# Joint attention: one minimum and one exponential over the four banks of a half in place of four each

## The chip, the cores and the metric

The kernel runs on one core of one Trainium2 chip, in one launch. Times are device microseconds of that core, the median of several executions. The core's engines are TensorE (PE, matmuls and transposes), VectorE (DVE), ScalarE (ACT), GpSimd (POOL) and SyncE (SP, which issues most DMAs). Each runs its own list of instructions in order and waits on semaphores for the others.

## The reference

Images (8 x 3 x 96 x 96) are cut into 36 patches each and embedded, texts (8 x 128 tokens) go through four layers of a small encoder with banded attention; both are joined to 164 rows of width 192 per batch. What the change touches is the attention over the joined rows that follows, with 12 heads of 16:

```python
h = jnp.concatenate([h, _L0_txt_ref(...)], axis=1)          # 8 x 164 x 192
h = h + _L0_attn_ref(_layernorm(h, axis=-1), ...)
h = h + _L0_ffn_ref(_layernorm(h, axis=-1), ...)
...
dots = jnp.einsum('bhnd,bhmd->bhnm', q, k) / jnp.sqrt(jnp.float32(D))
attn = jax.nn.softmax(dots, axis=-1)
out = jnp.einsum('bhnm,bhmd->bhnd', attn, v)
```

Everything is float32.

## The kernel before

The work is done in pairs of batches (`PAIRS` = 4). Sixteen text steps (4 layers x 4 pairs) come first, then the joint stage from about 390 us on, which is written out without loops. Each engine's block is a hand-written order; there is no scheduler.

In the joint stage each batch `b` (0 to 7) passes through the same steps, with the heads as 3 groups `l` (`JR`) of 4 rows `r` (`R`). Keys are held negated and scaled, so the largest score is the smallest number, and the exponential has the scale -1.

1. `j_scores(b, half)` (PE, L1574): the 164 queries go in two halves of 82 (`NH`). For each half 12 matmuls (164 columns each) fill the four banks of `banks_s`: bank `r` gets its three heads, 3 x 164 = 492 columns (`JR * N`) of its 512.
2. `j_lowest(b, ...)` (DVE, L1075): the minimum over the 164 keys of each query and head, one instruction per bank, 82 x 492 to 82 x 3, into `jlow[half]` (the trace shows it as `ps`, whose memory it uses). Four per half, eight per batch.
3. `j_turn_lowest(b)` (PE, L1583) turns the minima of both halves, and `j_queries_with_lowest(b)` (DVE, L1084) adds them to the queries (`pT` in the trace) as a 17th row.
4. `j_turned_scores(b, half)` (PE, L1595): the scores again, keys by queries, with the minimum taken off in the matmul, into the same four banks.
5. `j_prob(b, ...)` (ACT, L696): the exponential, one instruction per bank, 82 x 492, into `jpT` (`mask` in the trace). Four per half, eight per batch.
6. `j_weigh(b)` (PE, L1607), turning back (L1614), normalising (DVE, L1091 and L1095, `jatt`), transposing (L1532), the copy `jaT` (ACT, L712), the projection (L1625, L1631), norm (`jn`, L1167) and the MLP (L1643 up, GELU L734 on ACT, L1653 down) follow, for the pair before.

All banks of a half are free for the next step only when all four have been read. PE therefore waits for counts: `j_scores(b, 1)` for the fourth minimum of the first half (`j_max` at `nth(b, 3)` = 8b + 4), `j_turn_lowest(b)` for the eighth, `j_turned_scores(b, 1)` for the fourth exponential (`j_prob_s` at `nth(b, 3)`), and `j_weigh(b)` and `j_scores(b + 1, 0)` for the eighth. Between these steps PE's list has the projections, the MLP and the turning of values of other pairs.

`j_even(p)` and `j_odd(p)` are the lists for batches 2p and 2p + 1 on each engine. In `j_even` of ACT the copy `jaT` stands between the second and the third exponential of the first half; in the last `j_odd` the norm of DVE and a last copy of ACT stand in the middle of a four in the same way.

Of the kernel before, what the change touches and what calls it, by code (L numbers as in the profile page):

```python
# [25 lines left out]
ALU = mybir.AluOpType  # L26
ACT = mybir.ActivationFunctionType
AX_X = mybir.AxisListType.X

B, T, D, H, HD, L, FF = 8, 128, 192, 12, 16, 4, 768  # L30
IMG_SIDE, PATCH, CH = 96, 16, 3
NI = (IMG_SIDE // PATCH) ** 2
N = NI + T
NH = N // 2
# [3 lines left out]
R, PADH = 4, 32  # L38
# [9 lines left out]
STRIP = 32  # L48
# [13 lines left out]
JR, JC = 3, 6  # L62
JT = 8

def program(nc, a_, out):
    ctx = ExitStack()
    with ctx:
# [3 lines left out]
        def sem(name):  # L71
            return ctx.enter_context(nc.semaphore(name))
# [98 lines left out]
        jlow = [p_[:].rearrange("p r t -> p (r t)")[0:NH, 0:JR * 128].rearrange("p (l c) -> p l c", l=JR) for p_ in ps[0:2]]  # L171
        jpT = mask[:].rearrange("p s u t -> p (s u t)")[0:NH, 0:2 * H * N].rearrange("p (k h t) -> p k h t", k=2, h=H)
# [16 lines left out]
        banks_s = ctx.enter_context(nc.psum_tensor("banks_s", [128, 4, 512], F32))  # L189
        banks_m = ctx.enter_context(nc.psum_tensor("banks_m", [128, 4, 512], F32))  # L190
        bank = [banks_s[:, i, :] for i in range(4)] + [banks_m[:, i, :] for i in range(4)]
# [87 lines left out]
        def both(s, n):  # L279
# [15 lines left out]
        j_score, j_max, j_low_ps, j_qa, j_turned, j_prob_s, j_pv = (sem(f"j_{n}") for n in (  # L295
            "score", "lowest", "lowest_turned", "queries_with_lowest", "turned_score", "prob", "pv"))
# [6 lines left out]
        def half_of(b, h):  # L303

            return 2 * b + h + 1
# [222 lines left out]
        def _(act):  # L528
            a = nc.scalar
# [137 lines left out]
            def j_queries_and_values(n, half, at):  # L667
                act.wait_ge(j_qv_ps, 2 * n + half + 1)
                if n >= 2 and half == 0:
                    act.wait_ge(j_turned, 4 * n - 4)  # L670
                    act.wait_ge(j_v_ps, 3 * n - 3)
                a.activation(jqv[n % 2].rearrange("p u (t c) -> p u t c", c=H)[:, :, :, JC * half:JC * half + JC],
                             bank[at][:, 0:JR * N].rearrange("p (u t c) -> p u t c", u=2, c=JC), ACT.Copy).then_inc(j_qv, 1)
# [13 lines left out]
                to = jva[n % 2][:].rearrange("p u k l r d -> p (u k l) r d")[:, 4 * third_:4 * third_ + 4, :, 0:HD]  # L687
                a.activation(to, bank[at][0:NH, :].rearrange("p (i r d) -> p i r d", i=4, r=R)[:, :, :, HD:STRIP], ACT.Copy).then_inc(j_va, 1)

            def j_prob(b, *tiles):  # L690
                for i in tiles:
                    r, half = i % 4, i // 4
                    act.wait_ge(j_turned, half_of(b, half))
                    if b:
                        act.wait_ge(j_pv, b)
                    a.activation(jpT[:, half, JR * r:JR * r + JR, :], bank[r][0:NH, 0:JR * N].rearrange("p (l t) -> p l t", l=JR),  # L696
                                 ACT.Exp, scale=-1.0).then_inc(j_prob_s, 1)

            def j_weighed(b):
                u = b % 2  # L700
                act.wait_ge(j_pv, b + 1)
                if b >= 2:
                    act.wait_ge(j_ob, third(b // 2 - 1, 2))
                src = bank[0 if b == B - 1 else 4][:, 0:JR * N].rearrange("p (l t) -> p l t", l=JR)
                a.activation(jot[:, :, T + u * NI:T + (u + 1) * NI], src[:, :, 0:NI], ACT.Copy)
                a.activation(jot[:, :, u * (T + IP):u * (T + IP) + T], src[:, :, NI:N], ACT.Copy).then_inc(j_ot, 1)

            def j_transposed_attention(q):
                act.wait_ge(j_aT_ps, q + 1)
                if q:  # L710
                    act.wait_ge(j_wo_ps, 2 * q)
                a.activation(jaT[0:KD], banks_m[0:KD, 1:3, 0:PT], ACT.Copy).then_inc(j_aT, 1)  # L712
# [24 lines left out]
            def j_even(p):  # L737
                b = 2 * p
                n = p + 1 if p < LAST else None
                j_weighed(b - 1)  # L740
                if n:
                    j_queries_and_values(n, 0, 7)
                j_prob(b, 0, 1)
                j_transposed_attention(p - 1)
                j_prob(b, 2, 3)
                if n:
                    j_queries_and_values(n, 1, 4)
                j_prob(b, 4, 5, 6, 7)
                if p == 1:
                    j_values(n, 0, 5)  # L750
                elif not n:
                    j_values(LAST, 1, 5)
                    j_values(LAST, 2, 4)

            def j_odd(p):
                b = 2 * p + 1
                n = p + 1 if p < LAST else None
                j_weighed(b - 1)
                if n:
                    j_keys(n, 0, 5)  # L760
                for i in range(4):
                    j_gelu_of(p - 1, i)
                a.activation(table[:, 0:1], ones_row[0:1, 0:1], ACT.Exp)
                if n:
                    j_values(n, 1 if p == 1 else 0, 6)
                j_prob(b, 0, 1, 2, 3)
                if n:
                    j_keys(n, 1, 5)
                    if p == 1:
                        j_values(n, 2, 4)  # L770
                    j_prob(b, 4, 5, 6, 7)
                else:
                    j_prob(b, 4, 5)
                    j_last_transposed_attention(0)
                    j_prob(b, 6, 7)

            j_queries_and_values(0, 0, 2)
            j_queries_and_values(0, 1, 3)
# [4 lines left out]
            j_values(0, 1, 5)  # L783
            j_values(0, 2, 4)
            h1T_copy(STEPS - 1, False)
            j_prob(0, 0, 1, 2, 3)
            j_prob(0, 4, 5, 6, 7)
            gelu(STEPS - 1, 1)
            gelu(STEPS - 1, 0)
            gelu(STEPS - 1, 2)  # L790
# [3 lines left out]
            j_queries_and_values(1, 1, 7)  # L794
            j_keys(1, 0, 6)
            j_keys(1, 1, 5)
            j_prob(1, 0, 1, 2, 3)
            j_values(1, 0, 4)
            j_values(1, 1, 7)
            j_prob(1, 4, 5, 6, 7)  # L800
            j_values(1, 2, 7)
            for p in range(1, PAIRS):
                j_even(p)
# [10 lines left out]
        def _(dve):  # L814
            v = nc.vector
# [16 lines left out]
            for t_ in (hT, aT, jaT, jx1T):  # L832
                i = v.memset(t_[KD:KD + 1, :, :], 1.0)
# [135 lines left out]
            def second_sum(y):  # L969
                dve.wait_ge(s_down, y + 1)  # L970
                dve.wait_ge(s_h1b, y + 1)
                residual(1, y, down_at(y), h1b[:])
# [90 lines left out]
                step(s, False)  # L1063
            step(STEPS - 1, False, last=True)

            def j_lowest(b, *tiles):
                if b == 0:
                    dve.wait_ge(j_zero, 1)
                else:
                    dve.wait_ge(j_low_ps, b)  # L1070
                for i in tiles:
                    r, half = i % 4, i // 4
                    dve.wait_ge(j_score, half_of(b, half))
                    s_ = bank[r][0:NH, 0:JR * N].rearrange("p (l t) -> p l t", l=JR)
                    v.tensor_reduce(jlow[half][:, :, STRIP * r + HD], s_, AX_X, ALU.min).then_inc(j_max, 1)  # L1075

            def j_queries_with_lowest(b):

# [110 lines left out]
            x_stats(1)  # L1189
            x_apply(1)  # L1190
            first_sum(STEPS - 1)
            j_lowest(0, 0, 1, 2, 3)
            first_norm(STEPS - 1, False)
            j_lowest(0, 4, 5, 6, 7)
            j_queries_with_lowest(0)
            second_sum(STEPS - 2)
            stats(1, STEPS - 2)
            xT_copy(1, 5)
            second_norm(STEPS - 2)
            j_lowest(1, 0, 1, 2, 3)  # L1200
            x_stats(2)
            j_lowest(1, 4, 5, 6, 7)
            j_queries_with_lowest(1)
            x_apply(2)
            xT_copy(2, 4)

            def j_even(p):
                b, q, z = 2 * p, p - 1, p - 2
                j_lowest(b, 0, 1, 2, 3)
                if p == 1:  # L1210
                    second_sum(STEPS - 1)
                    stats(1, STEPS - 1)
                if p == 2:
                    xT_copy(3, 5)
                if z >= 0 and p < LAST:
                    j_sum_words(z)
                j_lowest(b, 4, 5, 6, 7)
                j_normalise(q, 0)
                j_queries_with_lowest(b)
                j_normalise(q, 1)  # L1220
                j_normalise(q, 2)
                if p == LAST:
                    j_sum_words(z)
                if p == 1:
                    second_norm(STEPS - 1)
                if z >= 0:
                    j_sum_image(z)
                j_first_sum(q)

            def j_odd(p):  # L1230
                b, q = 2 * p + 1, p - 1
                if p < LAST:
                    j_lowest(b, 0, 1, 2, 3)
                    j_norm(q)
                else:
                    j_lowest(b, 0, 1)
                    j_norm(q)
                    j_lowest(b, 2, 3)
                j_x1T_copy(q)
                if p + 2 < PAIRS:  # L1240
                    x_stats(p + 2)
                j_lowest(b, 4, 5, 6, 7)
                j_queries_with_lowest(b)
                if p + 2 < PAIRS:
                    x_apply(p + 2)
                if p == LAST:
                    j_normalise(LAST, 0)
                    j_sum_words(LAST - 1)
                    j_last_first_sum(0)
                    j_last_norm(0)  # L1250
# [703 lines left out]
```

## Time and profile before

| | us |
|---|---|
| median of 3 runs | 576.15 |
| lowest, highest | 574.9, 576.37 |
| the profiled execution | 575.37 |
| its span, first to last instruction | 573.5 |
| PE busy | 545.4 |
| DVE busy | 355.7 |
| ACT busy | 331.5 |
| POOL busy | 176.6 |

The profile is of one execution. Busy time is the time in which an engine had an instruction in work; instructions of one engine may overlap in part, so the span of several in a row is less than the sum of their durations. Ends of matmuls are modelled. The granted clock of PE was 1.000 of full speed over the whole span. An engine's idle time is put down to the instruction that released it.

### The profile page before, as it was taken

What the parts mean: (1) busy time and instruction counts of PE and PEld (TensorE: products, weight loads), DVE (VectorE), ACT (ScalarE), POOL (GpSimd) and SP (SyncE); (2) the same over time, 40 slices, a digit from 0 to 9 for tenths busy, and PEclk for the clock granted to TensorE, in tenths of its full rate; (3) what the DMA queues carried; (4) which work ended last, traced back from release to release, by engine and by line L of the source; (5) the groups of instructions that cost most, each with busy time, mean ns of one, the idle gap of its engine ahead of it and who ended that gap; (6) DMA issues with size and microseconds to landing.
All of it is one profiled execution on the core that took longest, in us unless ns stands there. A gap on an engine that the chain in (4) does not pass through costs nothing.

```text
span 573.5 us, 16686 instructions
## 1 busy us (share of the span) xinstructions
PE 545.4 (95%) x6447; PEld 464.4 (81%) x6447; DVE 355.7 (62%) x912; ACT 331.5 (58%) x656; POOL 176.6 (31%) x239
## 2 busy tenths in 40 slices
PE   6789999999999999999999999989999999999897
PEld 5668888888898898888888987868677888877886
DVE  6657677676676686676766766855437615616431
ACT  1346776866767758768667677562543453353531
POOL 5724343443353344434434533430100100000000
PEclk9999999999999999999999999999999999999999
DMA  6971011002102002102002010000000000000000
GB/s 96 240 161 13 2 16 17 0 23 49 55 0 31 0 10 62 43 12 29 2 10 56 11 50 1 1 2 3 3 3 2 3 2 22 3 2 19 1 15 23
DMA packets 43260, 15.69 MB, mean 27 GB/s; under 512 B 30619, under 2 KB 42353, under 8 KB 43218
## 3 DMA queue, kind: packets, MB, share of 16 engines
q1 hardware_dynamic: 42834, 14.29, 11.5%
q0 software_dynamic: 384, 0.79, 0.9%
q8 instruction: 33, 0.54, 0.4%
q14 instruction: 9, 0.07, 0.0%
HBM read 14.06 MB, written 1.01 MB: 26 GB/s over the span
## 4 chain that ended last, share of the span: by engine, by line
PE 83%; DVE 5%; ACT 4%; issue 3%; SPq 2%; POOL 1%; DMA 0%; ACTq 0%; DVEq 0%
PE banks_m L1458 10%; PE banks_s L1358 7%; PE banks_m L1427 7%; PE banks_s L1349 6%; PE banks_m L1314 5%; PE banks_m L1332 4%; PE banks_m L1449 4%; PE banks_m L1376 4%; PE banks_m L1402 4%; PE banks_m L1643 4%; PE banks_m L1323 2%; PE banks_m L1293 2%; PE banks_s L1595 2%; PE banks_s L1574 2%; PE banks_m L1653 2%
## 5 line engine op out<-in xcount | busy, mean ns | idle before, releaser
L439 POOL TENSOR_TENSOR ps<-ps,mx 128x512 f32<-128x512 f32 x96 | 100.0, 1042 | 144.3 <-DVE mx L887 144.3
L884 DVE TENSOR_TENSOR ps<-banks_s,mask 128x512 f32<-128x512 f32 x96 | 65.6, 683 | 37.5 <-PE banks_s L1349 37.5
L596 ACT ACTIVATE pT<-banks_s 128x512 f32<-128x512 f32 x96 | 51.4, 585 | 39.7 <-PE banks_s L1358 39.7
L590 ACT ACTIVATE ps<-ps 128x512 f32<-128x512 f32 x96 | 59.4, 629 | 23.7 <-POOL ps L439 23.7
L1458 PE MATMUL banks_m<-w,f 128*128 128x192 f32 x384 | 69.5, 331 | 0.0
L887 DVE TENSOR_REDUCE mx<-ps 128x4 f32<-128x512 f32 x96 | 65.9, 686 | 3.3
L1458 PEld LDWEIGHTS banks_m<-w,f 128*128 128x128 f32 x384 | 61.6, 190 | 5.1 <-issue 5.1
L1075 DVE TENSOR_REDUCE ps<-banks_s 82x3 f32<-82x492 f32 x64 | 38.3, 658 | 33.2 <-PE banks_s L1574 33.2
L1358 PE MATMUL banks_s<-ident,ps 128*128 128x128 f32 x384 | 50.2, 273 | 1.5 <-ACT ps L590 1.5
L1358 PEld LDWEIGHTS banks_s<-ident,ps 128*128 128x128 f32 x384 | 44.1, 141 | 4.7 <-ACT ps L590 2.3
L696 ACT ACTIVATE mask<-banks_s 82x492 f32<-82x492 f32 x64 | 32.1, 574 | 24.9 <-PE banks_s L1595 24.9
L1427 PE MATMUL banks_m<-h1T,w 128*128 128x256 f32 x180 | 45.3, 387 | 0.7 <-ACT h1T L541 0.7
L1427 PEld LDWEIGHTS banks_m<-h1T,w 128*128 128x128 f32 x180 | 32.8, 189 | 9.6 <-issue 4.6
L585 ACT ACTIVATE f<-banks_m,b 128x256 f32<-128x256 f32 x96 | 38.3, 472 | 2.0 <-PE banks_m L1449 0.2
L1349 PE MATMUL banks_s<-k,q 32*128 32x256 f32 x384 | 36.5, 400 | 0.8 <-ACT pT L596 0.8
L508 POOL TENSOR_TENSOR jve<-jmv,eps 128x3 f32<-128x3 f32 (+2 forms) x5 | 1.0, 192 | 109.4 <-DVE jmv L1106 109.4
L1314 PE MATMUL banks_m<-hT,wqk 97*128 97x256 f32 (+1 forms) x128 | 30.5, 380 | 1.6 <-SPq L362 1.6
L1349 PEld LDWEIGHTS banks_s<-k,q 32*128 32x128 f32 x384 | 22.5, 184 | 10.0 <-issue 8.9
L1449 PE MATMUL banks_m<-h1T,w 64*128 64x256 f32 x180 | 27.6, 411 | 0.0
L1376 PEld LDWEIGHTS banks_m<-pT,va 128*32 128x32 f32 x768 | 20.4, 110 | 8.2 <-issue 8.1
L1314 PEld LDWEIGHTS banks_m<-hT,wqk 97*128 97x128 f32 (+1 forms) x128 | 23.0, 190 | 4.7 <-issue 2.1
L1376 PE MATMUL banks_m<-pT,va 128*32 128x128 f32 x768 | 24.3, 274 | 2.5 <-issue 2.5
(224 smaller groups left out, 1024.2 us busy)
## 6 DMA issues: line engine op xcount, KB each, us to landing
w<-in_w SPq DMA_DIRECT2D x4, 576.0 KB, 4.1
ln<-in_ln SPq DMA_DIRECT2D x8, 192.0 KB, 3.0
w<-in_w SPq DMA_DIRECT2D x4, 288.0 KB, 3.2
w<-in_w SPq DMA_DIRECT2D x12, 96.0 KB, 3.1
jw<-in_jw SPq DMA_DIRECT2D x2, 576.0 KB
hid<-in_patches SPq DMA_DIRECT2D x1, 864.0 KB
out<-jout SPq DMA_DIRECT2D x8, 96.0 KB
wqk<-in_wqkv SPq DMA_DIRECT2D x8, 72.0 KB
```

The costliest lines, as they stand in the source:

```text
L439: g.tensor_tensor(ps[i][:], ps[i][:], m, ALU.subtract).then_inc(s_centred, 1)
L590: a.activation(ps[i][:], ps[i][:], ACT.Exp, scale=SCALE).then_inc(s_prob, 1)
L596: a.activation(pT[i][:].rearrange("p r t -> p (r t)"), turned_bank(i), ACT.Copy).then_inc(s_pT, 1)
L884: v.tensor_tensor(ps[i][:].rearrange("p (u j) t -> p u j t", u=2), score_bank(i).rearrange("p (u j t) -> p u j t", u=2, j=2), m, ALU.add). ...
L887: v.tensor_reduce(mx[:, i, :], ps[i][:], AX_X, ALU.max).then_inc(s_max, 1)
L1314: i = t.matmul(TXT[2][:, j * 2 * T:(j + 1) * 2 * T], wqk[0:kdim(k), k, (0, 256)[j]:(0, 256)[j] + 128], hT[0:kdim(k), k, :], start=(k == 0) ...
L1349: m = t.matmul(score_bank(4 * g + r)[:, u * 2 * T:(u + 1) * 2 * T], q[rows_, u, :], k[rows_, u].rearrange("p j t -> p (j t)"), start=True, ...
L1358: m = t.transpose(turned_bank(i)[:, r * T:(r + 1) * T], ps[i][:, r, :], ident[:])
L1376: m = t.matmul(weighed[STRIP * r:STRIP * r + STRIP, i * T:(i + 1) * T], va[:, u, h, :], pT[i][:, r, :], start=True, stop=True)
L1427: t.matmul(up_at(y, m), w1[:, m * 128:(m + 1) * 128], h1T[:, 0, :], start=(m not in (2, 3)), stop=False)
L1449: i = t.matmul(up_at(y, m), w1[rows_, lo:lo + 128], h1T[rows_, 1, :], start=False, stop=(m >= 2))
L1458: i = t.matmul(down_at(y)[:, u * D:(u + 1) * D], f[:, c, u * T:(u + 1) * T], w2[:, c, :], start=(c == 0), stop=(c == FC - 1))
```

## The change

`j_lowest(b, half, lo, hi)` and `j_prob(b, half, lo, hi)` now each issue one instruction over the banks `lo` to `hi` (all four unless given) in place of one a bank. The instruction adds `hi - lo` to the semaphore at its end, so the counts that PE waits for stay what they were. Its input is 82 partitions x 4 banks x 3 heads x 164 columns, 492 of every 512; the minimum writes 82 x 4 x 3 values, the exponential 1968 columns in one piece. Where something stood in the middle of a four, the four is split in two instructions over two banks each: three first halves (batches 2, 4 and 6) and the last half of batch 7 on ACT, the first half of batch 7 on DVE. The cores of the diff:

```diff
-            def j_prob(b, *tiles):
-                for i in tiles:
-                    r, half = i % 4, i // 4
-                    act.wait_ge(j_turned, half_of(b, half))
-                    if b:
-                        act.wait_ge(j_pv, b)
-                    a.activation(jpT[:, half, JR * r:JR * r + JR, :], bank[r][0:NH, 0:JR * N].rearrange("p (l t) -> p l t", l=JR),
-                                 ACT.Exp, scale=-1.0).then_inc(j_prob_s, 1)
+            def j_prob(b, half, lo=0, hi=R):
+                n = hi - lo
+                act.wait_ge(j_turned, half_of(b, half))
+                if b:
+                    act.wait_ge(j_pv, b)
+                a.activation(jpT[:, half, JR * lo:JR * hi, :].rearrange("p (r l) t -> p r l t", r=n),
+                             banks_s[0:NH, lo:hi, 0:JR * N].rearrange("p r (l t) -> p r l t", l=JR), ACT.Exp, scale=-1.0).then_inc(j_prob_s, n)
...
-            def j_lowest(b, *tiles):
+            def j_lowest(b, half, lo=0, hi=R):
                 if b == 0:
                     dve.wait_ge(j_zero, 1)
                 else:
                     dve.wait_ge(j_low_ps, b)
-                for i in tiles:
-                    r, half = i % 4, i // 4
-                    dve.wait_ge(j_score, half_of(b, half))
-                    s_ = bank[r][0:NH, 0:JR * N].rearrange("p (l t) -> p l t", l=JR)
-                    v.tensor_reduce(jlow[half][:, :, STRIP * r + HD], s_, AX_X, ALU.min).then_inc(j_max, 1)
+                n = hi - lo
+                dve.wait_ge(j_score, half_of(b, half))
+                s_ = banks_s[0:NH, lo:hi, 0:JR * N].rearrange("p r (l t) -> p r l t", l=JR)
+                to = jlow[half].rearrange("p l (r c) -> p r l c", r=R)[:, lo:hi, :, HD]
+                v.tensor_reduce(to, s_, AX_X, ALU.min).then_inc(j_max, n)
...
-                j_prob(b, 0, 1)
+                j_prob(b, 0, 0, 2)
                 j_transposed_attention(p - 1)
-                j_prob(b, 2, 3)
+                j_prob(b, 0, 2, 4)
...
-                j_prob(b, 4, 5, 6, 7)
+                j_prob(b, 1)
...
-                    j_lowest(b, 0, 1)
+                    j_lowest(b, 0, 0, 2)
                     j_norm(q)
-                    j_lowest(b, 2, 3)
+                    j_lowest(b, 0, 2, 4)
```

All other calls change as `j_prob(b, 1)` does. PE's list is the same as before.

DVE in the even stage of pair 1 (batch 2), before: the minima of both halves, with the sum and the statistics of the last text step between them, then the normalising (`jrden`, `jatt`) and the queries with the minima (`pT0`).

```order
L1075 TENSOR_REDUCE ps0<-banks_s 82x3 [waits j_score,j_lowest_turned]
L1075 TENSOR_REDUCE ps0<-banks_s 82x3 [waits j_score] x3
L914 TENSOR_TENSOR z2<-banks_m,h1b 128x384 [waits s_h1_with_bias,s_down_psum]
L920 BN_STATS st1<-z2 128x6 [waits s_z1]
L920 BN_STATS st1<-z2 128x6
L923 MEMSET tick 128x1 [waits s_stats1]
L925 BN_AGGR mv1<-st1 128x2 x2
L1075 TENSOR_REDUCE ps1<-banks_s 82x3 [waits j_score,j_lowest_turned]
L1075 TENSOR_REDUCE ps1<-banks_s 82x3 [waits j_score] x3
L1091 RECIPROCAL jrden<-banks_m 128x12 [waits j_ob]
```

The same place after:

```order
L1074 TENSOR_REDUCE ps0<-banks_s 82x4x3 [waits j_score,j_lowest_turned]
L913 TENSOR_TENSOR z2<-banks_m,h1b 128x384 [waits s_h1_with_bias,s_down_psum]
L919 BN_STATS st1<-z2 128x6 [waits s_z1]
L919 BN_STATS st1<-z2 128x6
L922 MEMSET tick 128x1 [waits s_stats1]
L924 BN_AGGR mv1<-st1 128x2 x2
L1074 TENSOR_REDUCE ps1<-banks_s 82x4x3 [waits j_score,j_lowest_turned]
L1090 RECIPROCAL jrden<-banks_m 128x12 [waits j_ob]
```

Nothing moved against anything else; two times four rows became two.

ACT in the same stage, before: the weighed values of batch 1 (`jot`), queries of the next pair (`hid`), and the exponentials (`mask`) with the copy `jaT` among them.

```order
L706 ACTIVATE jot<-banks_m 128x3x128
L672 ACTIVATE hid<-banks_m 128x82x6 [waits j_v_ps,j_turned_score,j_qv_ps]
L696 ACTIVATE mask<-banks_s 82x492 [waits j_pv,j_turned_score] x2
L712 ACTIVATE jaT<-banks_m 96x656 [waits j_aT_ps]
L696 ACTIVATE mask<-banks_s 82x492 [waits j_pv,j_turned_score] x2
L672 ACTIVATE hid<-banks_m 128x82x6 [waits j_qv_ps]
L696 ACTIVATE mask<-banks_s 82x492 [waits j_pv,j_turned_score] x4
```

The same place after:

```order
L705 ACTIVATE jot<-banks_m 128x3x128
L672 ACTIVATE hid<-banks_m 128x82x6 [waits j_v_ps,j_turned_score,j_qv_ps]
L695 ACTIVATE mask<-banks_s 82x984 [waits j_pv,j_turned_score]
L711 ACTIVATE jaT<-banks_m 96x656 [waits j_aT_ps]
L695 ACTIVATE mask<-banks_s 82x984 [waits j_pv,j_turned_score]
L672 ACTIVATE hid<-banks_m 128x82x6 [waits j_qv_ps]
L695 ACTIVATE mask<-banks_s 82x1968 [waits j_pv,j_turned_score]
```

The copy `jaT` keeps its place in the middle of the first half.

## Rows read from the trace of the kernel before

**Rows 1.** The page: span, busy time, chain that ended last.
```profile
span 573.5 us, 16686 instructions
PE 545.4 (95%) x6447; PEld 464.4 (81%) x6447; DVE 355.7 (62%) x912; ACT 331.5 (58%) x656; POOL 176.6 (31%) x239
PE 83%; DVE 5%; ACT 4%; issue 3%; SPq 2%; POOL 1%; DMA 0%; ACTq 0%; DVEq 0%
```

**Rows 2.** The page's groups: busy us, mean ns of one | idle before, releaser.
```profile
L887 DVE TENSOR_REDUCE mx<-ps 128x4 f32<-128x512 f32 x96 | 65.9, 686 | 3.3
L1075 DVE TENSOR_REDUCE ps<-banks_s 82x3 f32<-82x492 f32 x64 | 38.3, 658 | 33.2 <-PE banks_s L1574 33.2
L696 ACT ACTIVATE mask<-banks_s 82x492 f32<-82x492 f32 x64 | 32.1, 574 | 24.9 <-PE banks_s L1595 24.9
```

**Rows 3.** PE's waits, 390 us to the end: us in total, times, longest.
```profile
PE banks_s L1595 <- ACT mask L696: 2.2, 4, 1.0
...
PE banks_m L1532 <- DVE jn L1167: 0.7, 2, 0.5
PE banks_s L1574 <- ACT mask L696: 0.5, 1, 0.5
...
PE banks_s L1574 <- DVE ps L1075: 0.5, 1, 0.5
PE banks_s L1583 <- DVE ps L1075: 0.2, 1, 0.2
PE banks_m L1625 <- ACT jaT L712: 0.2, 1, 0.2
```

**Rows 4.** Groups by shape, other column counts on ACT and DVE.
```profile
L647 ACT ACTIVATE mask<-mask 128x3072 f32<-128x3072 f32 x1 | 2.7, 2748 | 0.0
L712 ACT ACTIVATE jaT<-banks_m 96x656 f32<-96x656 f32 x3 | 2.1, 714 | 0.0
...
L1174 DVE COPY jx1T<-banks_m 96x656 f32<-96x656 f32 x3 | 2.5, 833 | 1.7 <-PE banks_m L1532 1.7
L1118 DVE TENSOR_TENSOR jz<-banks_m,hid 128x384 f32<-128x384 f32 x2 | 1.1, 558 | 5.3 <-PE banks_m L1625 5.3
```

**Rows 5.** DVE's timeline at three fours: start us, span us, instruction, idle before.
```profile
433.41 2.40 DVE L1075 TENSOR_REDUCE ps<-banks_s 82x3 f32<-82x492 f32 x4 [1.26 <-PE banks_s L1574]
...
490.79 2.37 DVE L1075 TENSOR_REDUCE ps<-banks_s 82x3 f32<-82x492 f32 x4
...
528.78 1.25 DVE L1075 TENSOR_REDUCE ps<-banks_s 82x3 f32<-82x492 f32 x2 [0.95 <-PE banks_s L1574]
```

**Rows 6.** ACT's timeline at three places.
```profile
442.75 1.05 ACT L696 ACTIVATE mask<-banks_s 82x492 f32<-82x492 f32 x2 [2.17 <-PE banks_s L1595]
...
446.54 1.99 ACT L696 ACTIVATE mask<-banks_s 82x492 f32<-82x492 f32 x4 [0.61 <-PE banks_s L1595]
...
465.01 1.93 ACT L696 ACTIVATE mask<-banks_s 82x492 f32<-82x492 f32 x4
```

**Rows 7.** PE's timeline around five releases.
```profile
399.88 0.60 PE L1410 MATMUL banks_m<-ident,h 128*128 128x128 f32 x4
400.53 0.64 PE L1583 MATMUL banks_s<-ident,ps 82*128 82x82 f32 x6
...
440.14 0.65 PE L1583 MATMUL banks_s<-ident,ps 82*128 82x82 f32 x6 [0.22 <-DVE ps L1075]
...
494.08 0.77 PE L1532 MATMUL banks_m<-ident,jn 128*96 128x128 f32 x6 [0.23 <-DVE jn L1167]
...
507.54 1.08 PE L1595 MATMUL banks_s<-pT,hid 17*82 17x164 f32 x24 [1.00 <-ACT mask L696]
508.55 2.22 PE L1653 MATMUL banks_m<-jw,jf 128*128 128x192 f32 x12
...
516.61 1.47 PE L1653 MATMUL banks_m<-jw,jf 128*128 128x192 f32 x8
518.22 0.50 PE L1583 MATMUL banks_s<-ident,ps 82*128 82x82 f32 x4
```

More of the change, by code:

```diff
@@ L765, in j_odd @@
                     j_values(n, 1 if p == 1 else 0, 6)
-                j_prob(b, 0, 1, 2, 3)
+                j_prob(b, 0)
                 if n:
@@ L770, in j_odd @@
                         j_values(n, 2, 4)
-                    j_prob(b, 4, 5, 6, 7)
+                    j_prob(b, 1)
                 else:
-                    j_prob(b, 4, 5)
+                    j_prob(b, 1, 0, 2)
                     j_last_transposed_attention(0)
-                    j_prob(b, 6, 7)
+                    j_prob(b, 1, 2, 4)
             j_queries_and_values(0, 0, 2)
@@ L785, in _ @@
             h1T_copy(STEPS - 1, False)
-            j_prob(0, 0, 1, 2, 3)
-            j_prob(0, 4, 5, 6, 7)
+            j_prob(0, 0)
+            j_prob(0, 1)
             gelu(STEPS - 1, 1)
@@ L796, in _ @@
             j_keys(1, 1, 5)
-            j_prob(1, 0, 1, 2, 3)
+            j_prob(1, 0)
             j_values(1, 0, 4)
             j_values(1, 1, 7)
-            j_prob(1, 4, 5, 6, 7)
+            j_prob(1, 1)
             j_values(1, 2, 7)
@@ L1191, in _ @@
             first_sum(STEPS - 1)
-            j_lowest(0, 0, 1, 2, 3)
+            j_lowest(0, 0)
             first_norm(STEPS - 1, False)
-            j_lowest(0, 4, 5, 6, 7)
+            j_lowest(0, 1)
             j_queries_with_lowest(0)
@@ L1199, in _ @@
             second_norm(STEPS - 2)
-            j_lowest(1, 0, 1, 2, 3)
+            j_lowest(1, 0)
             x_stats(2)
-            j_lowest(1, 4, 5, 6, 7)
+            j_lowest(1, 1)
             j_queries_with_lowest(1)
@@ L1208, in j_even @@
                 b, q, z = 2 * p, p - 1, p - 2
-                j_lowest(b, 0, 1, 2, 3)
+                j_lowest(b, 0)
                 if p == 1:
@@ L1216, in j_even @@
                     j_sum_words(z)
-                j_lowest(b, 4, 5, 6, 7)
+                j_lowest(b, 1)
                 j_normalise(q, 0)
@@ L1232, in j_odd @@
                 if p < LAST:
-                    j_lowest(b, 0, 1, 2, 3)
+                    j_lowest(b, 0)
                     j_norm(q)
                 else:
-                    j_lowest(b, 0, 1)
+                    j_lowest(b, 0, 0, 2)
                     j_norm(q)
-                    j_lowest(b, 2, 3)
+                    j_lowest(b, 0, 2, 4)
                 j_x1T_copy(q)
@@ L1241, in j_odd @@
                     x_stats(p + 2)
-                j_lowest(b, 4, 5, 6, 7)
+                j_lowest(b, 1)
                 j_queries_with_lowest(b)
```

## Prediction

> **What bounds the kernel now.** I read the page first. TensorE (PE) is busy for 95% of the span and carries 83% of the chain that ended last; VectorE (DVE) carries 5% of it and ScalarE (ACT) 4% [rows 1]. So the kernel is bound by PE, and DVE or ACT count only where PE stands still for them. The change touches two groups of instructions, 64 minima on DVE of 658 ns and 64 exponentials on ACT of 574 ns [rows 2], all in the joint stage (390 us to the end). They come in 16 fours each, 8 batches times 2 halves.
>
> The second view is the list of waits of PE in that stage [rows 3]. PE waits 2.2 us in four places for exponentials before the second turned scores, 0.7 us in two places for the normalised rows (which stand behind a minimum on DVE), 0.5 us once for an exponential before scores, 0.5 us and 0.2 us once each for a minimum, and 0.2 us for the copy `jaT` that stands behind two exponentials on ACT. That is 4.3 us of 183 in ten places. The rest of PE's standing still in that stage does not hang on the two groups.
>
> The third view is PE's timeline, for the waits too short for the list. Back to back, the next group of matmuls starts 0.07 us before the modelled end of the one before (507.54 + 1.08 against a start at 508.55) [rows 7]. A start 0.05 us behind that end is thus a stall of 0.12 us. I found six such places, of 0.08 to 0.21 us (at 400.53, 432.21, 445.40, 510.81, 514.56 and 518.22; the first and the last stand in [rows 7]). In each the four before had ended only 0.05 to 0.15 us ahead of PE's start. The releases by the other half of the 32 fours come while PE is still in matmuls that lie between, so what the change can give is far less than the time that it takes off DVE and ACT.
>
> **What one merged instruction saves.** Four minima do not cost 4 x 658 ns = 2.63 us. They span 2.37 to 2.40 us [rows 5], since the next starts before the one before has ended: the starts are (2.40 - 0.66) / 3 = 0.58 us apart, and 492 columns at 1.04 ns are 0.51. What is lost between two is only some 0.06 us. Likewise four exponentials span 1.93 to 1.99 us, not 2.31 [rows 6].
> - Merged minimum, 1968 columns: DVE's price of a column is 1.01 ns from the 384-column sum to the 656-column copy, and 1.07 from the minimum to that copy [rows 2, 4]. So 658 + 1476 x 1.04 = 2.20 us (2.15 to 2.24). Against 2.37 to 2.40 that saves **0.18 us**. There is a lower bound: the other reduction, with 512 columns in 4 rows, takes 28 ns more than the one with 492 in 3 [rows 2], of which 20 columns explain 21, so a row may cost 7 ns. The merged one has 9 rows more than a single one; with 0.06 us for these it saves 0.11.
> - Merged exponential: 577 ns is a single one that had waited, the 656-column copy takes 714 and the 3072-column one 2748 [rows 4], 0.84 ns a column either way. So 577 + 1476 x 0.84 = 1.81 us against 1.98: **0.17 us**, and 0.15 where the four span 1.93. With a like cost of rows it would be 0.08 to 0.10.
> - Where a four stays split in two (each even stage's first half on ACT, the last batch on both): 577 + 492 x 0.84 = 0.99 against 1.05 [rows 6], 0.06 a pair, and 0.66 + 0.51 = 1.17 against 1.25 [rows 5], 0.08 a pair on DVE.
> - That one instruction crosses banks: both 656-column copies read two banks (328 columns of each), and their price is on the line of the others [rows 4]. That is the nearest row; no row reads four.
> - Releases: PE waits for the fourth count of each half (`nth(b, 3)` and `nth(b, JT - 1)`) before and after, and the merged instruction adds the four counts at its end. No wait is added, nobody used the first three, and nothing changes place in a queue. What is queued behind a four on its engine gets the saving too: the normalising of the attention, the norm, `jaT`.
>
> **The sum.** At each place PE gets back the smaller of its stall and the saving of the four in front of it. From the list of waits [rows 3]: the four waits for exponentials 0.15 + 0.12 (two pairs) + 0.15 + 0.15 = 0.57; the two for the norm 0.18 + 0.08 (one pair) = 0.26; the wait for an exponential before scores 0.17; the wait for a minimum before scores 0.08 (the second pair of the same four); the one before the turning of the minima 0.18; `jaT` 0.06. Together 1.32. From the six short ones: 0.12 + 0.11 + 0.12 + 0.12 + 0.08 + 0.18 = 0.73. The sum is 2.05 us. One more short stall (489.26, 0.11) gives nothing: the minimum that follows it starts at 490.79 behind other work of DVE without waiting for PE [rows 5], and PE then waits for the norm behind it at 494.08 [rows 7] as long as before. The other saved time (32 fours x 0.17 = 5.4 us off DVE and ACT, less these 2) lies beside matmuls and is worth nothing. Where a stall goes wholly, PE is late next with its own matmuls; where it stays in part (1.00 us at 507.54 [rows 7]) the chain from the last GELU through the table load remains.
>
> The profiled execution took 575.37 us, with 573.5 in the span, so 573.3 after. The median of the runs shown is 576.15, 0.8 above that execution; from it, **574.1 us**, 0.36% less. A measurement of this kernel tells about 0.3% (1.7 us) from no change, so the forecast stands just beyond what can be told.
>
> **A rule against the trace.** The Trainium skill, "VectorE: DVE Perf Modes", section on the TRN2 errata, says that each VectorE or ScalarE instruction pays a fixed cost, with a table: 120 cycles plus the columns from PSUM on VectorE (0.96 GHz), 172 plus the columns on ScalarE (1.2 GHz). Its table would save 3 x 125 = 0.375 us a four on DVE and 0.43 on ACT; it is an estimate from that page, and the spans of four in the trace do not agree. The Trainium skill, "Perfetto Trace Analysis", section on optimizing Scalar/DVE operations, speaks against the change: engines that are not saturated but hold others up may gain by breaking instructions up. That would bite only if PE used a part of the four; it waits for the fourth count.
>
> **Rivals.**
> - *The whole fixed part goes.* A single minimum is 658 - 492 x 1.04 = 146 ns more than its columns; were three of these saved (0.44, and 3 x 164 = 0.49 on ACT), the stalls themselves would set the gain: 0.12 + 0.11 + 0.29 + 0.19 + 0.49 + 0.23 + 0.30 + 0.49 + 0.12 + 0.08 + 0.21 + 0.16 + 0.49 + 0.15 + 0.15 + 0.49 = 4.1 us, so 572.1. Against it: the merged minimum would end in 1.96 us, less than its columns take. By the Trainium skill's table named above (same page, same section) it would be an estimated 3.8 us.
> - *Smaller bubbles.* Rows or bank changes keep a cost in the merged pattern: 0.10 saved a four on DVE and 0.08 on ACT, half for pairs. The same places then give 0.58 + 0.68 = 1.3 us: 574.9, no change that can be told. For it: the 7 ns a row; also that chains which pass a stall, as at 489.26, may take back more than I saw.
> - *The merged instruction is run as its four parts.* Then 576.15. Nothing in the trace speaks for it; nothing excludes it.
> - *Slower: stepping over four banks costs.* If every bank change exposes the full latency, as four instructions without overlap would, the minimum takes 4 x 0.658 = 2.63 us and the exponential 2.31, 0.25 and 0.33 more than now, pairs 0.07 and 0.10 more. PE would lose this at the places above: 1.4 us behind minima and 2.5 us behind exponentials, 3.9 in all: 580.1. It decides from 2.40 us a minimum and 1.98 an exponential on; some 0.11 us over these make it slower by 0.3%. Against it: the copies over two banks.
>
> **How the numbers follow.** Forecast 0.50; smaller bubbles 0.32; run as parts 0.06; the whole fixed part 0.04; slower 0.08. The forecast itself reaches from 1.5 to 2.9 us of gain (0.11 to 0.25 a four), with 0.7 us for the scatter of a median, so some of it falls within 0.3% and some of it does not. Faster by over 0.3%: 0.48; within: 0.44; slower: 0.08. The range takes in the forecast, the smaller bubbles and no change: 572.8 to 576.6. It leaves out the slower case and the whole fixed part, 0.12 in all.
>
> **What the profile after would show.** 15 merged minima of 1968 columns and 2 of 984, near 2.20 and 1.17 us; 12 merged exponentials and 8 halves, near 1.81 and 0.99. PE's waits for exponentials near 1.6 us in place of 2.2, PE's busy time unchanged, span near 571.5. I am wrong if merged ones take over 2.3 and 1.9 us (the step of the price), or if they take what I say and the span is within 1 us of before: then chains past the stalls took it back (the step of the sum).

## The result, and the profile after

| | before | after |
|---|---|---|
| median, us (4 runs each) | 575.52 (574.66 to 576.37) | 571.59 (571.3 to 572.52) |
| ratio, with its 95% interval | | 0.9944 (0.9919 to 0.9968) |
| profiled execution, us | 575.37 | 572.52 |
| its span, us | 573.5 | 570.7 |

The kernel became faster, as forecast, and by more: 3.9 us between the medians where 2.05 were worked out, and the time lies 1.2 us below the range. Timed again later with 12 executions at a time the ratio was 0.9965 (0.9951 to 0.9978) and 0.9966 (0.9945 to 0.9987), 0.35% where the prediction had 0.36%. Most of what follows is on how these two findings go together.

The page of the kernel after: span, busy time, and the two groups (lines moved up by one against [rows 2]).

```profile
span 570.7 us, 16559 instructions
...
PE 545.3 (96%) x6447; PEld 464.8 (81%) x6447; DVE 352.8 (62%) x865; ACT 329.1 (58%) x612; POOL 176.6 (31%) x239
...
L1074 DVE TENSOR_REDUCE ps<-banks_s 82x12 f32<-82x1968 f32 (+1 forms) x17 | 35.3, 2076 | 33.2 <-PE banks_s L1573 33.1
...
L695 ACT ACTIVATE mask<-banks_s 82x1968 f32<-82x1968 f32 (+1 forms) x20 | 29.5, 1476 | 25.3 <-PE banks_s L1594 13.0
```

PE's busy time is the same to 0.1 us, so what went is PE's standing still. DVE and ACT lost 2.9 and 2.4 us of busy time, which is not what the kernel gained.

DVE's timeline after, at the three places of [rows 5] (start us, span us):

```profile
432.18 2.21 DVE L1074 TENSOR_REDUCE ps<-banks_s 82x12 f32<-82x1968 f32 x1 [1.20 <-PE banks_s L1573]
...
489.04 2.17 DVE L1074 TENSOR_REDUCE ps<-banks_s 82x12 f32<-82x1968 f32 x1
...
526.21 1.18 DVE L1074 TENSOR_REDUCE ps<-banks_s 82x6 f32<-82x984 f32 x1 [0.85 <-PE banks_s L1573]
```

and ACT's, for [rows 6]:

```profile
441.34 0.99 ACT L695 ACTIVATE mask<-banks_s 82x984 f32<-82x984 f32 x1 [2.03 <-PE banks_s L1594]
...
445.06 1.81 ACT L695 ACTIVATE mask<-banks_s 82x1968 f32<-82x1968 f32 x1 [0.59 <-PE banks_s L1594]
...
503.60 1.79 ACT L695 ACTIVATE mask<-banks_s 82x1968 f32<-82x1968 f32 x1
```

The merged instructions take 2.21 and 1.81 us where 2.20 and 1.81 were forecast. PE's waits in the joint stage answer to [rows 3]:

```profile
PE banks_s L1594 <- ACT mask L695: 1.6, 3, 0.9
PE banks_m L1549 <- issue: 0.8, 2, 0.6
...
PE banks_m L1531 <- DVE jn L1166: 0.5, 1, 0.5
PE banks_s L1573 <- DVE ps L1074: 0.4, 1, 0.4
PE banks_s L1573 <- ACT mask L695: 0.4, 1, 0.4
```

The wait for exponentials is 1.6 us, as foretold. The other waits behind a four are shorter or have fallen off the list, except the one for `jaT`, which stays at 0.2.

**Two traces laid over each other.** PE's 6447 matmuls are the same in both kernels. The start of each in one trace less its start in the other gives a shift, and a stall that changed is a step in it. From the kernel before to the kernel after it has these steps: 0.5 us before 16 us, 0.2 us at 357 us, 0.4 us inside the projections at 420 and 424 us, and 1.7 us in small steps at the places named in the prediction. Together these are the 2.85 us by which PE's last matmul came earlier. So the change accounts for 1.7 us; the other 1.1 is in places that it does not touch.

### The profile page after: what moved, and what is told of

It reads as the page before. It is cut to its first block and busy times, and to the rows that moved or that the text cites. A ratio compares the mean times of both kernels' runs of the same rounds, so it can differ in the third digit from the quotient of the medians.

```text
span 570.7 us, 16559 instructions
## 1 busy us (share of the span) xinstructions
PE 545.3 (96%) x6447; PEld 464.8 (81%) x6447; DVE 352.8 (62%) x865; ACT 329.1 (58%) x612; POOL 176.6 (31%) x239
## 5 line engine op out<-in xcount | busy, mean ns | idle before, releaser
L1074 DVE TENSOR_REDUCE ps<-banks_s 82x12 f32<-82x1968 f32 (+1 forms) x17 | 35.3, 2076 | 33.2 <-PE banks_s L1573 33.1
L695 ACT ACTIVATE mask<-banks_s 82x1968 f32<-82x1968 f32 (+1 forms) x20 | 29.5, 1476 | 25.3 <-PE banks_s L1594 13.0
```

## Experiments

**The kernel before against itself, and the kernel after again.** No edit.

> The kernel before, unchanged, timed against itself. Both theories: no difference, within 0.3 us of it. Its trace shows the scatter: where PE starts its first real matmuls (15.9 us before, 15.4 after) and how long it stands still inside the projections (0.48 and 0.75 us before, 0.61 and 0.21 after) in another execution of the same program.

> The kernel after, unchanged, timed again. Theory A (the gain is the stalls behind the fours, 1.7 us by the two traces compared place by place; the rest of the 2.8 us between the two spans, 0.5 us in the first 20 us and 0.4 us inside the projections, is scatter of one execution): about 1.7 to 2.1 us below the kernel before. Theory B (the shorter instruction lists also save the start and the standing still inside the projections, each time): 2.8 to 3.9 us below, as the first measurement had it, and the trace again shows PE's first projection near 15.4 us.

Measured: the kernel before against itself 573.33 against 573.97 us, ratio 0.9985 (0.9962 to 1.0009). The kernel after took 571.62 us against 573.97 for all other executions of the kernel before in that measurement, ratio 0.9965 (0.9951 to 0.9978), which is 2.0 us. That is what theory A says. The trace of the repeated kernel before shows the scatter. PE's first projection began at 15.91 us in the first trace, at 14.77 in this one, and between 14.7 and 15.4 in nine other traces (of several kernels). Inside the projections of the joint stage PE stands still with nothing that the profile names ("issue"). In the first trace that came to 2.2 us in four places; in this one it is 0.4. PE's timeline of this run near 422 us:

```profile
420.31 1.61 PE L1550 MATMUL banks_m<-xT,jwk 96*32 96x82 f32 x75
422.12 0.62 PE L1550 MATMUL banks_m<-xT,jwk 96*32 96x82 f32 x21 [0.20 <-issue]
```

The first trace had the same 75 and 21 matmuls, with 0.75 us between them. Over eleven traces the sum of these gaps was 0.4 to 2.2 us, without order by kernel (before 2.2 and 0.4; after 1.8, 1.3 and 0.7). Both scatters belong to the execution. The trace from which the prediction was read had the largest value of each.

**One part alone.** In the first only the DVE side of the diff, in the second only the ACT side:

```diff
-                for i in tiles:
...
-                    v.tensor_reduce(jlow[half][:, :, STRIP * r + HD], s_, AX_X, ALU.min).then_inc(j_max, 1)
+                v.tensor_reduce(to, s_, AX_X, ALU.min).then_inc(j_max, n)
```

> Only the minima are merged, the exponentials stay four. Theory A: the places behind minima, 0.8 us below the kernel before (0.7 to 0.9), in the joint stage alone. Theory B: over 1.4 us, half of 2.8 or more.

> Only the exponentials are merged, the minima stay four. Theory A: the places behind exponentials, 1.1 us below the kernel before (0.9 to 1.3), in the joint stage alone; with the minima alone it adds up to both merged. Theory B: over 1.4 us, and the two parts need not add up.

Measured: 573.83 us (ratio 0.9996, 0.9982 to 1.0011) and 572.80 (0.9982, 0.9965 to 0.9999). The medians carry the scatter of the execution: for the minima alone the median shows no gain, since 7 of its 12 executions had a mean clock below 1. The executions at clock 1.0 have means of 572.73 us (5) and 572.58 (9) against 573.39 for the kernel before. The traces tell more: place by place the minima alone gave 0.76 us, the exponentials alone 0.95, and both 1.71, so the two parts add up to 0.01 us. The waits of PE in the joint stage with the minima alone merged:

```profile
PE banks_s L1595 <- ACT mask L696: 2.2, 4, 1.0
PE banks_m L1550 <- issue: 1.2, 2, 0.8
```

and with the exponentials alone:

```profile
PE banks_s L1594 <- ACT mask L695: 1.6, 3, 0.9
PE banks_m L1531 <- DVE jn L1166: 0.8, 2, 0.5
```

The first leaves the waits for exponentials at 2.2. The second shortens them and lengthens the wait for the norm from 0.7 to 0.8: there PE gains 0.11 us at 489.26 and gives it back at 494.08, because DVE's minimum between the two does not wait for PE. That is the stall of which the prediction said that it gives nothing.

The table holds the steps of the shift against the first trace of the kernel before, in us gained (the place by its time in that trace).

| place | predicted | both | minima | exponentials | pairs |
|---|---|---|---|---|---|
| 400.53 | 0.12 | 0 | 0 | 0 | 0 |
| 432.21 | 0.11 | 0.11 | | 0.11 | 0.07 |
| 440.14 | 0.18 | 0.19 | 0.20 | | 0.13 |
| 445.40 | 0.12 | 0.08 | | 0.08 | 0.07 |
| 467.00 | 0.15 | 0.16 | | 0.15 | 0.11 |
| 485.99 | 0.12 | 0.07 | | 0.07 | 0.07 |
| 489.26 and 494.08 | 0.18 | 0.20 | 0.21 | 0 | 0.13 |
| 507.54 | 0.15 | 0.14 | | 0.14 | 0.09 |
| 510.81 | 0.12 | 0.12 | | 0.12 | 0.07 |
| 514.56 | 0.08 | 0.09 | 0.09 | | 0.09 |
| 518.22 | 0.18 | 0.15 | 0.15 | | 0.09 |
| 522.82 and 527.57 | 0.23 | 0.15 | | 0.13 | 0.09 |
| 530.95 and 532.20 | 0.16 | 0.10 | 0.11 | | 0.11 |
| 544.69 | 0.15 | 0.15 | | 0.15 | 0.10 |
| sum | 2.05 | 1.71 | 0.76 | 0.95 | 1.22 |

**Half the merging, and the cost doubled.** Pairs for every four:

```diff
+                if hi - lo == R:
+                    j_prob(b, half, 0, 2)
+                    j_prob(b, half, 2, 4)
+                    return
```

(the same in `j_lowest`), and, from the kernel before, two instructions a bank:

```diff
-                    a.activation(jpT[:, half, JR * r:JR * r + JR, :], bank[r][0:NH, 0:JR * N].rearrange("p (l t) -> p l t", l=JR),
-                                 ACT.Exp, scale=-1.0).then_inc(j_prob_s, 1)
+                    for lo, hi in ((0, 2), (2, 3)):
+                        e = a.activation(jpT[:, half, JR * r + lo:JR * r + hi, :],
+                                         bank[r][0:NH, lo * N:hi * N].rearrange("p (l t) -> p l t", t=N), ACT.Exp, scale=-1.0)
+                    e.then_inc(j_prob_s, 1)
```

> Every four is two instructions over two banks each, minima and exponentials alike. Theory A (each gap between two instructions costs about 0.06 us and counts only where PE stands still behind the four): two of three gaps go, so 0.12 of the 0.18 us a four; at the same places as in the kernel after, PE gains about 1.2 us in place of 1.7. Rival (what counts is the step from one bank to one wide instruction, such as its wait and its release): either nothing or all of the 1.7 us.

> The cost doubled: every bank's minimum and exponential is cut in two instructions (two heads, one head), eight a half in place of four. Theory A: four more gaps, 0.23 us a four more than in the kernel before (minima 2.6 us a four, exponentials 2.2); PE loses that at each of its 16 places, and at two or three more that had less slack than 0.23: about 3.3 us slower than before, some 576.8. Rival (PE has slack that the traces do not show): under 2 us slower.

Measured: pairs 572.29 against 573.38 us, ratio 0.9972 (0.9954 to 0.999), and 1.22 us place by place. Eights 579.64, ratio 1.008 (1.0051 to 1.0109), 6.3 us slower by the medians where 3.3 were expected. The groups of the kernel with eights, by shape:

```profile
L1078 DVE TENSOR_REDUCE ps<-banks_s 82x2 f32<-82x328 f32 x64 | 31.1, 486 | 34.1 <-PE banks_s L1578 34.1
L697 ACT ACTIVATE mask<-banks_s 82x328 f32<-82x328 f32 x64 | 28.7, 448 | 25.6 <-PE banks_s L1599 25.6
...
L1078 DVE TENSOR_REDUCE ps<-banks_s 82x1 f32<-82x164 f32 x64 | 20.0, 313 | 0.0
```

One row of 164 columns more costs 173 ns on DVE (313 to 486), and the third 172 (486 to 658). Every row here brings 164 columns, so these durations cannot tell what a row costs by itself: 1.05 ns a column and nothing a row fits them, and so do 1.00 ns a column and 8 ns a row, which would fit the 28 ns between the two reductions of [rows 2] too. What a row costs stays open. The lower bound of the prediction falls by another number: the merged minimum takes 2.21 us and not the 2.26 that go with a saving of 0.11. Place by place the eights lost 0.24 us at nearly every place, 4.1 us in all; more than expected came from 453.54 (0.25), 458.72 (0.25) and 400.53 (0.4), where the slack before was less than I had allowed. What comes on top in this trace, 3.3 us, is one event, seen in the stretches below (PE busy, PEld, DVE, ACT, POOL, then the granted clock):

```profile
530.00:533.00 3.00, 2.39 (x54) 1.80 (x46) 3.00 (x10) 1.27 (x3) 0.00 (x0) 1.00 0.01 3
533.00:536.00 3.00, 2.40 (x30) 2.08 (x30) 2.31 (x7) 0.66 (x1) 0.00 (x0) 0.75 0.02 5
536.00:540.00 4.00, 4.00 (x16) 4.00 (x16) 1.58 (x6) 0.58 (x1) 0.00 (x0) 0.50 0.00 0
540.00:545.00 5.00, 5.00 (x36) 5.00 (x35) 0.73 (x1) 1.16 (x2) 0.00 (x0) 0.87 0.00 0
```

PE's granted clock was at half (1.2 in place of 2.4 GHz) from about 534.5 to 541, right behind three stalls of 0.76, 0.61 and 0.60 us. Four of the five timed executions of this kernel had a mean clock below 1; the fifth took 577.41 us, 4.0 above the mean of the kernel before at clock 1.0.

**What is late next.** With stalls of 0.28 and 0.85 us left at 467.00 and 507.54, the copy of the turned values was moved behind the merged exponential:

```diff
-                if n:
-                    j_values(n, 1 if p == 1 else 0, 6)
                 j_prob(b, 0)
                 if n:
+                    j_values(n, 1 if p == 1 else 0, 6)
                     j_keys(n, 1, 5)
```

and in a second kernel the copy `jaT` as well:

```diff
+                if n:
+                    j_prob(b, 0)
+                    j_transposed_attention(p - 1)
+                else:
...
```

> The kernel after, with the copy of the turned values on ACT moved behind the merged exponential of the first half in the odd stages of pairs 1 and 2. There the exponential stood 0.26 us behind that copy, and PE still waits 0.28 and 0.85 us. Theory A: 0.26 us at each of the two places, 0.5 us below the kernel after. Rival (the chain that passes there, or the copy itself, is late next): no gain or a loss.

> As the one before, and in the even stages of pairs 1 and 2 the copy jaT stands behind one merged exponential in place of between two halves. Theory A: the stalls of 0.13 and 0.17 us there go too, and jaT still lands before PE asks for it (0.6 us to spare): 0.8 us below the kernel after, 2.6 us below the kernel before in the joint stage. Rival: jaT comes too late and PE waits for it at the projection.

Measured: 571.13 us, ratio 0.9946 (0.9924 to 0.9967), and 570.76, ratio 0.9954 (0.9929 to 0.998). Against the kernel after, the first has two steps of 0.26 us at the two places, and behind 425 us only one other: 0.12 us lost inside the projection at 451, which the second does not lose. The second has the two steps and 0.12 and 0.16 us: 0.80 in all, as expected. Nothing was late next. ACT and PE of the second kernel in the even stage of pair 1:

```profile
440.30 1.81 ACT L695 ACTIVATE mask<-banks_s 82x1968 f32<-82x1968 f32 x1 [2.02 <-PE banks_s L1597]
442.01 0.70 ACT L711 ACTIVATE jaT<-banks_m 96x656 f32<-96x656 f32 x1
```

```profile
440.87 1.91 PE L1552 MATMUL banks_m<-xT,jwqv 96*32 96x82 f32 x96
442.71 1.08 PE L1597 MATMUL banks_s<-pT,hid 17*82 17x164 f32 x24
443.72 1.57 PE L1627 MATMUL banks_m<-jwo,jaT 96*128 96x192 f32 x8
```

The exponential ends at 442.11, before PE asks for it, and `jaT` at 442.71, 1 us before its projection. This kernel is the fastest of all by executions at clock 1.0: 570.73 us against 571.72 for the kernel after and 573.39 for the kernel before.

**Filling PE's waits.**

```diff
+            keep_busy(12, bank[2], bank[3])
             j_inputs(0, 0)
...
+                if not n:
+                    keep_busy(3, bank[5])
                 j_mlp_in(q)
+                if not n:
+                    keep_busy(3, bank[5])
                 j_scores(b, 1)
```

> The kernel before, with PE given transposes of no use where it only waits: 12 ahead of the transposes of the first joint rows (where it stood still 1.7 us near 377 us), and twice 3 in the last odd stage (where it stood still 0.49 and 0.48 us near 531 us). They end before what PE waits for. Theory C (PE's clock sometimes halves for 3.4 us right behind these two places, 1.2 to 1.7 us lost each time, and that makes most of the scatter over 0.5 us): fewer executions with a mean clock below 1, 1 in 10 in place of 25 in 74 of the kernel before, and a mean 0.4 to 0.7 us below it. Rival (the halving comes by chance, wherever PE is): as many as before, no gain.

> The kernel with eight instructions a half, which had a mean clock below 1 in 4 of 5 executions and lost 3.2 us right behind 533 us in its trace, with the same transposes filled in. Theory C: at most half of the executions with a clock below 1, and a median 1.5 us or more below that kernel's 579.6. Rival: no difference.

> The kernel after, a third time. All theories: 1.7 to 2.1 us below the kernel before where both have the clock at 1.0; in the joint stage of the trace the same shifts place by place, to 0.02 us.

> The merged kernel with both copies moved, and the transposes filled in. Theory C: 2.6 to 2.9 us below the kernel before by executions at clock 1.0, over 3 by the mean of all. Rival: as without them, or slower, where the transposes hold PE up.

Measured: 576.16 us (ratio 1.0038, 1.0017 to 1.0059), 580.63 (1.0104, 1.0069 to 1.014), 571.99 (0.9966, 0.9945 to 0.9987) and 573.22 (0.9979, 0.9951 to 1.0006). The filling made each kernel slower, so theory C's forecasts of the times failed. Part of that is a fault of the edit. PE's timeline of the first, near 377 us:

```profile
376.66 1.50 PE L1273 MATMUL banks_s<-ident 128*128 128x128 f32 x12 [1.43 <-ACT pT L596]
378.00 0.73 PE L1532 MATMUL banks_s<-ident,xn 128*96 128x128 f32 x6
```

The transposes had to wait 1.43 us for the last copy of the text stage, since they write to its bank, and so began when the joint rows were almost there. PE's shift against the first trace of the kernel before steps back by 1.07 us there. It steps back by another 1.0 us near 391 us, where PE stands still for 0.8 us with nothing that the profile names; the kernels without the filling have no such wait there, and its cause is open. The transposes near 531 us cost nothing. Executions with a mean clock below 1 were 2 of 12 in the first (the kernel before: 36 of 103), 2 of 6 in the second (eights: 4 of 5), 3 of 12 in the last (without the filling: 2 of 12). The first two are in the direction of theory C and the last is not, and the numbers are too small to decide it. In the trace of the second the half clock came at 444.3 to 447.7 us, at neither of the filled places, behind stalls of 0.46 and 0.49 us:

```profile
441.54 0.65 PE L1587 MATMUL banks_s<-ident,ps 82*128 82x82 f32 x6 [0.46 <-DVE ps L1078]
...
443.01 1.08 PE L1599 MATMUL banks_s<-pT,hid 17*82 17x164 f32 x24 [0.49 <-DVE pT L1088]
...
445.17 3.10 PE L1554 MATMUL banks_m<-xT,jwqv 96*32 96x82 f32 x96
```

The kernel after, a third time, has its steps behind the fours where they were.

## Why the prediction was right and wrong

- **The bound.** Right. PE's busy time stayed at 545 us, and of 5.3 us taken off DVE and ACT 1.7 reached the end.
- **The price of a merged instruction.** Right to 0.01 us: 2.21 and 1.81 against 2.20 and 1.81, pairs 1.18 and 0.99 against 1.17 and 0.99. Stepping over four banks costs nothing in duration, and the rivals "smaller bubbles", "run as its parts", "whole fixed part" and "slower" fall with that. By the Trainium skill's table ("VectorE: DVE Perf Modes", the TRN2 errata) merging would save an estimated 0.375 and 0.43 us a four. The traces do not agree, they have 0.19 and 0.17: instructions in a row overlap, starting 0.58 us apart where one takes 0.66 [rows 5].
- **Place by place.** 1.71 us in place of 2.05, with the same gain in each of the traces. Terms of two kinds were mis-sized. At 400.53 the step is taken back at once: PE gains 0.2 us before the turning of the minima and then stands still 0.25 us before the MLP, because the copy `h1T` on ACT was already the later one. PE and ACT of the kernel after there:

```profile
399.57 0.64 PE L1582 MATMUL banks_s<-ident,ps 82*128 82x82 f32 x6
400.46 0.67 PE L1437 MATMUL banks_m<-h1T,w 128*128 128x256 f32 x2 [0.25 <-issue]
```

```profile
399.77 0.60 ACT L541 ACTIVATE h1T<-banks_m 128x512 f32<-128x512 f32 x1 [3.21 <-PE banks_m L1409]
```

  The prediction did not ask at this place what is late next. At 445.40, 485.99, 518.22 and 530.95 the gain is 0.03 to 0.06 less than worked out, and `jaT` with the stall after it (522.82 and 527.57) gave 0.15 in place of 0.23. Here the prediction took the duration alone: a wide exponential begins 0.05 us later after its release and a wide minimum 0.03 (below), which is about what is missing at each.
- **The stall that gives nothing** (489.26): what PE gains there by the exponential is given back at 494.08 while the minima are four. With both merged the two places together gave 0.20 us, which is what the minima alone gave (0.21), as the prediction had it.
- **The absolute time.** Here the prediction failed, and the step is the one that hung the sum on the median of the runs shown, with "0.7 us for the scatter of a median". The kernel before has since been executed 103 times more: median 573.76 us, from 572.28 to 580.44. The 576.15 was 2.4 us above that median. The kernel after was at 571.6 to 572.0 in all three measurements. So of the 3.9 us between the first medians about 2 were the change, and the rest lies in the first executions of the kernel before. The profiled one (575.37 us at clock 1.0) is above every one of the 67 later executions at clock 1.0, and its trace shows the latest start and the longest gaps of all. The four timed ones have no trace. Only 23 of the 103 took as long as the fastest of these four (574.66), so why all four were high stays open. At clock 1.0 the mean of the 67 is 573.39 and that of 23 executions of the kernel after 571.72: 1.67 us, give or take 0.3, which agrees with the sum of the steps.
- **The range.** With a gain of 1.5 to 2.9 us and 0.7 for the scatter, its low end comes to 572.55 and not 572.8. The measured 571.59 lies below either.
- **The scatter** has three parts that the traces show: when the first weights are in (1.2 us between the earliest and the latest first projection), the gaps inside the projections (0.4 to 2.2 us), and stretches of 3.4 us or more at half clock. What sets the gaps isn't settled. Whether the change itself makes half-clock stretches rarer, by shorter stalls near 530 us, stays open too: 5 of 28 executions of the kernel after had a mean clock below 1 against 36 of 103 of the kernel before. It would explain that all executions together differ by 2.1 us in the mean and those at clock 1.0 by 1.7. But the repeated kernel before and the one with the minima alone also had such a stretch at 378 to 381.4 us, behind a stall of 1.67 us that the change does not touch.

## What to carry to other kernels

Where one engine is busy nearly all the time, price a saving on another engine stall by stall: the smaller of the stall and of what is saved in front of it, and ask at each place what arrives next. Several small instructions in a row cost their columns once and some 0.06 us for each gap, not their durations added up, so merging them is worth only the gaps. A gain of a few tenths of a per cent is read far better from two traces laid over each other, matmul by matmul, than from medians of three or four executions; and look for what can be moved behind the instruction that is waited for, which gave half as much again (0.8 us). A forecast of the absolute time should not rest on three executions: here these lay 2.4 us above the median of 103.

## What the runs showed of the hardware

- A wide instruction starts later after its release. Exponentials over one bank began 0.066 us after the modelled end of PE's last matmul in every trace (13 of 13 in the kernel before); those over two or four banks 0.116 us (up to 0.128 in two of 13), alike for 984 and 1968 columns. Those over 328 columns of one bank again began after 0.066. On DVE a minimum over one bank began 0.125 to 0.137 us after that end, one over two or four banks 0.155 to 0.167. PE and ACT of the kernel after, where 521.83 + 1.08 is 522.91:

```profile
521.83 1.08 PE L1594 MATMUL banks_s<-pT,hid 17*82 17x164 f32 x24
```

```profile
523.02 1.81 ACT L695 ACTIVATE mask<-banks_s 82x1968 f32<-82x1968 f32 x1 [1.93 <-issue]
```

  Which part of the wide pattern costs this wasn't tried. Reading a second bank does not cost it in every instruction: the copy `jx1T` on DVE reads 328 columns of each of two banks and began 0.037 us after the modelled end of PE's last matmul, as the copies from one bank did (`xT`, 0.036 to 0.037).
- Half-clock stretches: one in the repeated kernel before ran from 531.5 to 535 us, behind stalls of 0.48 and 0.48 us. The 24 matmuls in it took 5.29 us, and 24 alike take 3.56 a little later in the same trace:

```profile
529.89 1.08 PE L1574 MATMUL banks_s<-hid 16*82 16x164 f32 x24 [0.48 <-DVE ps L1075]
530.90 5.29 PE L1643 MATMUL banks_m<-jx1T,jw 96*128 96x164 f32 x24
```

  The same stalls were there in the first trace, at full clock throughout. So they don't bring it about each time.
- Behind 425 us and outside the half-clock stretches, PE's timeline repeated to 0.02 us between the two traces of the kernel before and between the three of the kernel after, so steps of 0.04 us can be read there from one trace. Ahead of that there are further differences between executions: the step of 0.16 us at 357 is there between the two traces of the kernel before too, and between 392 and 401 us these two differ by 0.13 us for a while.
